# Transformer step kernel: residual loads on another queue, rotations, tables, casts and final norms at other places, and a denser preparation in the global loop

## What was changed

The loads of XO move from SyncE's queue to GpSimd's (seven of a block before the load of XBF, one after it). The loads of the tables move to ScalarE's queue. The loads of XF are issued in slots 8 and 14, not both in slot 2. The casts of the second layer's W1 on GpSimd's queue start a step earlier and wait for the W1 matmuls of the step, as do its other loads up to step 6. The rotations run one slot earlier. In the core of a step ScalarE makes the last norms' factors two exponentials later, and VectorE defers the additions and norms of one stretch of groups (XO and statistics) behind the product of OU and the reciprocals. In the global loop the pieces of preparation lie in the first 85% of the loop, the last one at 92%.

```diff
--- before.py
+++ after.py
@@ -342,7 +342,10 @@
 
 def merge(a, b):
 
-    pos = [((i + 0.5) / len(a), 0, x) for i, x in enumerate(a)]
+
+    pos = [((i + 0.5) / len(a) * 0.85, 0, x) for i, x in enumerate(a)]
+    if a:
+        pos[-1] = (0.92, 0, a[-1])
     pos += [((i + 0.9) / len(b), 1, x) for i, x in enumerate(b)]
     return [x for _, _, x in sorted(pos, key=lambda y: y[0:2])]
 
@@ -412,8 +415,11 @@
     pool_w2(k, e, 0)
     for g in range(-1, NATT):
 
-        if 1 <= g <= 6:
-            for d in range((g - 1) * 2, min(DCH, g * 2)):
+        if 0 <= g <= 6:
+
+            e.wait_ge(s("w1m"), HCH * (g + 1))
+        if 0 <= g <= 5:
+            for d in range(g * 2, min(DCH, g * 2 + 2)):
                 pool_w1(k, e, 1, d)
         if g == 6:
             e.wait_ge(s("qk"), 8 * NW)
@@ -421,11 +427,16 @@
             pool_qkv(k, e, 1)
             e.wait_ge(s("wo"), 4 * NW)
             pool_wo(k, e, 1)
+        if g >= NW:
+            for j in range(7):
+                pool_xo(k, e, 8 * (g - NW) + j)
         if g + 2 < NATT:
 
             e.wait_ge(s("wo"), 4 * (g + 2))
             e.wait_ge(s("xs3"), 48 * (g + 2))
             pool_xbf(k, e, g + 2)
+        if g >= NW:
+            pool_xo(k, e, 8 * (g - NW) + 7)
         if g == 7:
 
             e.wait_ge(s("w2m"), 8 * NW)
@@ -494,6 +505,17 @@
     e.wait_ge(s("b2s"), 16)
     e.dma_start(out=k.W2R[HLAST:HLAST + 3, (HCH - 1) * DM:HCH * DM],
                 in_=k.scr_b2[:, 16 * l:16 * (l + 1), :].rearrange("a p c -> a (p c)")).then_inc(s("c2"), 16)
+
+
+def pool_xo(k, e, m):
+
+    s = k.s
+    n, half = divmod(m, 2)
+    if m >= 2:
+        e.wait_ge(s("xoa"), m - 1)
+    e.dma_start(out=k.XO[:, half * 512:(half + 1) * 512],
+                in_=k.scr_x0[n * 128:(n + 1) * 128, half * 512:(half + 1) * 512]
+                ).then_inc(s("xol%d" % half), 16)
 
 
 def pool_xbf(k, e, a):
@@ -525,7 +547,7 @@
                 e.dma_start(out=k.scr_a[l, 0:1, :].rearrange("o (p c) -> (o p) c", p=32), in_=k.ZROW[:, :]
                             ).then_inc(s("zs"), 16)
         if t == 24:
-            sp_tables(k, e, 0)
+            load_tables(k, e, 0)
         e.wait_ge(s("gap"), t + 1)
         c = (t % GRING) * DM
         e.dma_start(out=k.scr_x0[t * 128:(t + 1) * 128, :], in_=k.XG[:, c:c + DM]
@@ -578,7 +600,7 @@
                         ).then_inc(s("w1l%d" % sl), 16)
 
 
-def sp_tables(k, e, a):
+def load_tables(k, e, a):
 
     s = k.s
     w = a % NW
@@ -602,19 +624,6 @@
                 ).then_inc(s("xfl%d" % (n % 2)), 16)
 
 
-def sp_xo(k, e, m):
-
-    s = k.s
-    n, half = divmod(m, 2)
-    if m >= 64:
-        return
-    if m >= 2:
-        e.wait_ge(s("xoa"), m - 1)
-    e.dma_start(out=k.XO[:, half * 512:(half + 1) * 512],
-                in_=k.scr_x0[n * 128:(n + 1) * 128, half * 512:(half + 1) * 512]
-                ).then_inc(s("xol%d" % half), 16)
-
-
 def sp_block_out(k, e, f, sb):
 
     s = k.s
@@ -624,9 +633,6 @@
         e.wait_ge(s("xf"), 2 * n + 2)
         e.dma_start(out=k.scr_x1[n * 128:(n + 1) * 128, :], in_=src).then_inc(s("xfs%d" % (n % 2)), 16)
     else:
-        m = 2 * (n - 32)
-        sp_xo(k, e, m + 2)
-        sp_xo(k, e, m + 3)
         e.wait_ge(s("fin"), n - 31)
         e.dma_start(out=k.out[(n - 32) * 128:(n - 31) * 128, :], in_=src).then_inc(s("xfs%d" % (n % 2)), 16)
     if sb < 2:
@@ -638,14 +644,8 @@
     f, a = g, g + 1
     ffn, att = f >= 0, a < NATT
     for c in range(HCH):
-        if att and a > 0 and c == 0:
-            sp_tables(k, e, a)
-        if ffn and c == 2:
-            sp_xf(k, e, 4 * f)
-            sp_xf(k, e, 4 * f + 1)
-        if f == NW and c == 3:
-            sp_xo(k, e, 0)
-            sp_xo(k, e, 1)
+        if ffn and c in (8, 14):
+            sp_xf(k, e, 4 * f + (c - 8) // 6)
         if ffn and c % 2 == 1:
             sp_w1(k, e, f * DCH + c // 2 + 2)
     if att:
@@ -1111,6 +1111,8 @@
 def act_slot(k, e, a, c):
     s = k.s
     w = a % NW
+    if c == 0 and a > 0:
+        load_tables(k, e, a)
     if c == 1:
         for j, b in ((0, 6), (2, 4)):
             e.wait_ge(s("tr"), 4 * a + j + 1)
@@ -1181,6 +1183,8 @@
             if f >= NW and grp % 2 == 1:
                 act_last(k, e, f, grp // 2)
 
+    late = [fill_at(i) for p, i in order]
+
     for pos, (p, i) in enumerate(order):
         n = p * nt + i
         lo = 0 if w > 0 else 128 * i
@@ -1192,8 +1196,10 @@
         e.activation(k.AEX[:, (tb + n) % 3, :, lo:512], src[:, :, lo:512], AF.Exp).then_inc(s("ex"), 1)
         if p > 0 and i == 2:
             sums(p - 1)
-        last_norms(fill_at(i))
-    last_norms(3)
+
+        if pos >= 2:
+            last_norms(late[pos - 2])
+    last_norms(late[-2] + late[-1] + 3)
     sums(3)
     last_norms(23)
     last_norms(6)
@@ -1427,10 +1433,10 @@
             e.wait_ge(s("av"), tile_base(a))
         e.tensor_copy(k.VL[:, (w % 2) * 4 + t, :, 0:3:2, :],
                       k.ps(4 + c % 2).rearrange("p (a h d) -> p a h d", h=2, d=64)).then_inc(s("ve"), 1)
-    if 8 <= c <= 11:
-        rotate(c - 8)
-    if 16 <= c <= 19:
-        rotate(c - 12)
+    if 7 <= c <= 10:
+        rotate(c - 7)
+    if 15 <= c <= 18:
+        rotate(c - 11)
     if 3 <= c <= 6:
         sums(c - 3)
     if 11 <= c <= 14:
@@ -1552,8 +1558,12 @@
     last = len(order) - 1
     outs(3)
     gather(3)
-    outs(12)
+    ended = fill.done(12)
+    for grp in ended:
+        dve_out(k, e, f, grp)
     over_sums(3)
+    for grp in ended:
+        dve_last(k, e, f, grp)
     outs(11)
     residual(0, last + 1)
     residual(1, last + 2)
```

## What the kernel has to compute

```python
x = layernorm(x + global_attention(x))           # 1 head of 64, causal, 4096 tokens
x0 = x
for l in range(2):
    q, k, v = split(shift_token(x) @ wqkv[l])    # 8 heads of 64
    q, k = rotary_xpos(l2norm(q) * qs, l2norm(k) * ks)
    x = x + local_attention(q, k, v) @ wo[l]     # windows of 512, and the one before
    h = layernorm(shift_token(x)) * lg + lb
    a, g = split(h @ w1[l] + b1)                 # 1024 -> 2 x 2730
    x = x + (a * gelu(g)) @ w2[l] + b2           # 2730 -> 1024
out = layernorm(x0 + x)
```

## The kernel as it stood

| | before |
|---|---|
| time, median of 3 runs | 3233.16 us |
| the profiled execution, its own time | 3227.91 us |
| its span on the slowest core (core 2) | 3226.3 us |
| spans of all cores | 3183.2 to 3226.3 us |
| mean granted TensorE clock, core 2 | 0.963 of full speed |
| TensorE (PE) busy | 2872.0 us, 89% |
| VectorE (DVE) busy | 1669.9 us, 52% |
| ScalarE (ACT) busy | 1305.3 us, 40% |
| GpSimd (POOL) busy | 224.0 us, 7% |
| share of the chain that ended last: PE, DVE, DMA, ACT | 60%, 14%, 8%, 6% |
| of it, the loads of XO and of W1X | 3%, 4% |

### Profiler output for the unedited kernel

One profiled execution on the slowest core, in us unless ns is written; L12 is line 12 of the kernel. 1 busy time (PEld: TensorE's weight loads), 2 busy tenths in 40 slices (PEclk: granted clock), 3 DMA queues, 4 the chain that ended last, 5 costly groups with the idle time before them and its releaser, 6 DMA issues.

```text
span 3226.3 us, 47317 instructions; the slowest of 8 cores (3183.2 to 3226.3 us)
## 1 busy us (share of the span) xinstructions
PE 2872.0 (89%) x14797; PEld 1302.2 (40%) x15088; DVE 1669.9 (52%) x2959; ACT 1305.3 (40%) x1942; POOL 224.0 (7%) x257
## 2 busy tenths in 40 slices
PE   5767579999999999999899898989989898989998
PEld 3322234444444444444344343434344343434443
DVE  4676635454554536354445356464545555464543
ACT  3545434344343534353534244343524334343521
POOL 6341100000000000000000100000000000000000
PEclk8898689999999999999999999999999999999999
DMA  6699743746555554636563754334353534335353
GB/s 145 161 158 159 152 124 120 169 128 153 136 141 136 144 137 137 141 128 157 139 164 127 189 151 120 126 111 163 110 167 117 158 115 125 132 113 163 114 170 107
DMA packets 240545, 452.28 MB, mean 140 GB/s; under 512 B 75526, under 2 KB 125062, under 8 KB 240304
## 3 DMA queue, kind: packets, MB, share of 16 engines
q1 hardware_dynamic: 157392, 371.91, 35.1%
q0 software_dynamic: 70608, 59.75, 15.3%
q10 hardware_dynamic: 12304, 17.58, 1.9%
HBM read 408.00 MB, written 106.27 MB: 159 GB/s over the span
## 4 chain that ended last, share of the span: by engine, by line
PE 60%; DVE 14%; issue 9%; DMA 8%; ACT 6%; ACTq 1%; DVEq 1%; SPq 1%; POOL 0%; POOLq 0%
PE ps L718 14%; PE ps L717 13%; PE ps L741 11%; PE ps L760 9%; DMA sb_W1X<-scr_w 4%; DMA sb_XO<-scr_x 3%; PE ps L859 3%; PE ps L896 3%; ACT sb_AEX L1192 2%; PE ps L872 2%; DVE sb_MXT L1661 1%; DVE sb_T L1387 1%; DVE sb_RAW L1381 1%; DVE sb_U L1331 1%; DVE sb_OU L1513 1%
## 5 line engine op out<-in xcount | busy, mean ns | idle before, releaser
L718 PE MATMUL ps<-sb_H,sb_W1X 128*128 128x512 bf16 x2688 | 1031.2, 384 | 28.6 <-DVE sb_U L1331 18.5
L717 PE MATMUL ps<-sb_H,sb_W1X 128*128 128x512 bf16 x2532 | 971.0, 384 | 36.4 <-DMA sb_W1X<-scr_w 33.2
L741 PE MATMUL ps<-sb_W2R,sb_U 128*128 128x512 bf16 (+1 forms) x2709 | 682.7, 381 | 10.4 <-issue 6.8
L1331 DVE SCALAR_TENSOR_TENSOR sb_U<-ps,sb_CP,sb_GEL 128x512 bf16<-128x512 f32 x352 | 261.8, 748 | 813.9 <-ACT sb_GEL L1090 813.7
L1090 ACT ACTIVATE sb_GEL<-ps,sb_CP 128x512 f32<-128x512 f32 x352 | 241.0, 687 | 809.5 <-PE ps L718 795.0
L717 PEld LDWEIGHTS ps<-sb_H,sb_W1X 128*128 128x128 bf16 x2688 | 265.6, 99 | 375.7 <-issue 82.1
L718 PEld LDWEIGHTS ps<-sb_H,sb_W1X 128*128 128x128 bf16 x2688 | 265.6, 99 | 308.2 <-issue 13.6
L741 PEld LDWEIGHTS ps<-sb_W2R,sb_U 128*128 128x128 bf16 (+1 forms) x2816 | 243.7, 98 | 358.9 <-issue 137.8
L760 PE MATMUL ps<-sb_QKVW,sb_HT 128*128 128x512 bf16 x1533 | 362.6, 380 | 6.5 <-ACT sb_HT L1117 6.1
L1192 ACT ACTIVATE sb_AEX<-ps 128x1024 bf16<-128x1024 f32 (+3 forms) x312 | 299.3, 987 | 86.7 <-PE ps L872 85.9
L1546 DVE TENSOR_TENSOR sb_AEX<-sb_AEX,sb_MASK 128x256 bf16<-128x256 bf16 (+1 forms) x312 | 112.3, 363 | 280.6 <-ACT sb_AEX L1192 278.8
(11 more groups left out here) (131 smaller groups left out, 2771.6 us busy)
## 6 DMA issues: line engine op xcount, KB each, us to landing
sb_W1X<-scr_w SPq DMA_DIRECT2D x160, 1024.0 KB, 5.3
sb_XR<-scr_x SPq DMA_DIRECT2D x64, 512.0 KB, 7.7
scr_a<-sb_XR SPq DMA_DIRECT2D x64, 512.0 KB, 5.1
sb_XF<-scr_a SPq DMA_DIRECT2D x64, 512.0 KB, 7.7
scr_w<-w POOLq DMA_DIRECT2D x40, 512.0 KB, 33.9
sb_XG<-x SPq DMA_DIRECT2D x32, 512.0 KB, 10.2
scr_x<-sb_XG SPq DMA_DIRECT2D x32, 512.0 KB, 9.7
sb_XBF<-scr_x POOLq DMA_DIRECT2D x64, 256.0 KB, 9.1
```

The source lines that it names most:

```text
L717: e.matmul(k.ps(b), k.W1X[:, w0:w0 + 128], rhs, start=(dc == 0), stop=(dc == DC - 1))
L718: i = e.matmul(k.ps(b + 1), k.W1X[:, w0 + 2048:w0 + 2176], rhs, start=(dc == 0), stop=(dc == DC - 1))
L741: i = e.matmul(k.ps(4 + half), k.U[0:rows, c * 512 + sb * 128: c * 512 + (sb + 1) * 128], k.W2R[0:rows, c * DM + half * 512: c * DM + (hal ...
L1331: e.scalar_tensor_tensor(out=k.U[0:wd, c * 512:(c + 1) * 512], in0=k.ps(2 * (c % 2), 512, wd), scalar=k.cp("b1a%d_%d" % (f // NW, c), wd), ...
```

## Measured

Run time went down by 3.7%.

The kernel after took 3113.77 us (median of 4 runs, lowest 3110.15), before 3231.56; the ratio is 0.9634, 95% interval 0.9612 to 0.9656. That is 118 us less.

The account below looks back on a forecast made before the run. The prediction took TensorE to bound the kernel where the change acts. Its terms summed to 84 us, of which it took 72 because some would reappear as other waits, giving 3161 us, range 3125 to 3205.

Parts of the forecast that it names:

- The stall at a second-layer step's start: End of second-layer steps: late last XO pair delays U, and W1X queues behind stores; going almost wholly gives 47 us.
- the shifted XF loads: Loads of XF issued in other slots: a smaller term, set by judgement at 4 us.
- The term for the last norms: Norms no longer holding up ScalarE's exponentials: a third of the 33.7 us of waits behind them, 11 us.
- the product of OU: Product of OU and the reciprocals put ahead of the final norms: 6 us, by judgement.
- The casts: Strongest contrary case: W1 casts and XO loads on GpSimd's queue hold XBF up 10 us at some 15 steps; 3299 us.
- Rotations: Rotations one part earlier should remove most of the 17.8 us of waits for QK: 12 us.
- The global loop: Global loop: the last row gets a gap but the maxima before it are squeezed; 4 us, by judgement.
- The discount: Some waits will reappear as others, so of the 84 us sum only 72 are taken.

## Looking back

### Why the prediction was wrong in size though right in direction

**The main cause.** The kernel takes 3113.8 us instead of 3231.6 (ratio 0.963) because three separate holdups of TensorE went, and no single one is most of it. Measured each alone, on the mean span of the cores (of cores 0 to 3 for the norms and for the loads put back): the loads of the residual XO on GpSimd's queue 35 us (put back into the changed kernel they cost 39); the last norms out of the way of ScalarE's exponentials, with the product of OU ahead of a stretch of norms on VectorE, 31 us; the casts of the second layer's W1 away from the start of a first-layer step 21 us. Tables and XF loads add 6 to the casts. The sum of these is 93 us of the 106 by which the mean span fell.

**The stall at a second-layer step's start was seen rightly, and its size was wrong.** The prediction read from the chain that the last XO pair, behind four stores on SyncE's queue, lands late, that VectorE stands still and writes U late (the write that empties the bank which TensorE's next W1 matmuls need), and that TensorE waits; it put 47 us on it, adding 33.2 us of waits for W1X and 18.5 for U. With only the XO loads moved the kernel gained 35. The step that failed is taking all waits for W1X (the first feed-forward weights) for this stall's: 23.0 of the 33.2 us lie in steps 1 to 6 of the first layer, which has no XO, 9.6 in step 8, and under 1 in steps 9 to 14, where the stall stands. Asking for the waits of each step apart would have shown it. In step 8 GpSimd's queue converts the second layer's W2 beside the loads (22 DMAs on core 3), and SyncE's first three W1X loads took 14 to 21 us to land; with the XO loads alone moved the step fell by 6.7 us, with casts, tables and XF alone by 8.8, and in the kernel after 0.4 to 4.0 us of its wait are left. On the other side the stall was larger than its two named waits: the transposes of XBF waited behind the same late VectorE (18.2 us on that core, 3.3 to 14.2 on the others; the prediction has 4 for it, as the gain of the shifted XF loads), and they ran at a lower clock. TensorE's transposes of XBF at such a start in the kernel before, and slices around them:

```profile
2378.30 3.25 PE L790 MATMUL ps<-sb_IDB,sb_XBF 128*128 128x128 bf16 x32 [3.39 <-DVE sb_XF L1453]
...
2375.00:2380.00 5.00, 1.70 (x20) 1.73 (x21) 3.99 (x6) 0.00 (x0) 0.00 (x0) 0.87 0.39 116
2380.00:2385.00 5.00, 2.40 (x19) 1.79 (x18) 2.98 (x6) 4.52 (x7) 0.00 (x0) 0.79 0.71 237
2385.00:2390.00 5.00, 5.00 (x25) 2.26 (x24) 1.54 (x4) 1.24 (x3) 0.00 (x0) 1.00 1.04 369
```

TensorE is idle for 3.39 us before these transposes and 2.60 us behind them, and the granted clock of the two slices is 0.87 and 0.79, which is part of the time at 1.2 GHz and the rest at 2.4; in the next slice it is 1.00 again. The 32 transposes took 3.25 us, in the kernel after 1.95. In steps 9 to 14 of core 3 the same 5232 matmuls took 1004 us of busy time before and 992 after, at a clock of 0.99 and 1.00; these 12 us were in no term of the sum. The Trainium skill, "TensorE: Matmul & The Clock Gate", Part 1, says that idleness puts the array back to 1.2 GHz and that activity releases it; this trace agrees, by the 0.87 and 0.79 beside 1.00.

**The term for the last norms was the worst sized.** The prediction gave a third of the 33.7 us behind the exponentials, 11, and by judgement 6 for the product of OU (whose result OT had TensorE wait 12.2 us). Alone, this part gained 31 us: in six second-layer steps of one core the first wait fell from 24.5 to 4.6 us and the second from 8.0 to 1.2. "A third" rested on no row. The first layer is the yardstick that was there: it runs the same exponentials without last norms and waits 0.8 us a step, the second layer about 4, so some three quarters and not a third of the wait were the norms'. Between two exponentials of each of three steps looked at, ScalarE idled for 4.48 us for a statistic, to do 0.20 us of work; moved two exponentials later it found the statistic ready and idled for under 0.05.

**The casts were taken only as a danger, and they gave 21 us.** The prediction feared that casts ahead of XBF would hold it up by 10 us a step. The transposes of XBF wait for nothing in the kernel after (XBF landed after 7.9 us in the median, before 9.1). What it missed is what the casts did where they were: issued just before a step starts, they kept the DMA engines busy at a share of 1.09 while its first W1X loads ran (0.55 without), and TensorE waited 2.2 to 6.6 us for W1X in each of six steps on core 2 (7 to 23 us in sum on the eight cores). The rival, that SyncE's queue was late by tables and XF loads in front of the W1X load, fell: with the casts alone moved these waits are gone on every core, and the loads are issued no earlier in the step. The Trainium skill, "DMA: Bandwidth & Descriptors", section "Issuing engines are not separate DMA queues", says that DMAs from all issuing engines end on the same 16 engines and interleave; the trace agrees, as GpSimd's casts slowed SyncE's loads (16.6 and 14.6 us for the first two of a step, 6.0 and 4.8 once they were away). The same section says that another issuing engine saves only the time to issue, which is usually small. Here moving the XO loads gained 35 us, and the issue itself was not what it saved: the first half of the last pair no longer stood behind the four stores and was issued 6 us earlier, and the second half, issued at the same time, took 8.2 us to land and not 11.2.

**Rotations: the wait went, and the gain did not show alone.** 12 us were forecast; with the rotations alone the ratio was 0.998 (0.995 to 1.001). In the whole change the wait for QK is gone as well, and steps 1 to 5 take 167.3 us against 168.0 with casts, tables and XF alone; that this 0.7 us a step is the rotations' is likely, but was not measured by itself.

**XF loads: 4 us forecast.** Tables, XF and casts together gained 6 us more than the casts alone, in step 8 (186.8 to 177.7 us), while steps 9 to 14 gained nothing.

**The global loop: 4 us forecast, 3 us lost.** Until block 0's feed-forward begins, the changed kernel needs 438.8 us against 435.7 (439.3 over eight cores in the second kernel that has the denser order, 433.4 to 435.7 in all that have the old one). The rotations of step -1 lie there too, but moved alone they leave it at 434.9, and the other parts alone leave it at 433.4 to 435.0. That the denser order costs this is concluded from these rows; it was not measured alone, and single cores of one kernel lie up to 14 us apart there. The waits for the last maximum, from which a gain was expected, are still there: 13.2 to 17.2 us on the eight cores, before 14.3 to 14.6.

**Why the sum missed, and why the terms did not.** The terms came to 84 us, and measured alone they come to 90, because their errors cancel, which is luck:

| term | forecast | measured alone |
|---|---|---|
| XO loads away from SyncE's queue | 47 | 35 |
| last norms, and the product of OU ahead of them | 11 + 6 | 31 |
| rotations | 12 | none that shows |
| W1 casts | 0 | 21 |
| XF loads (measured with the tables) | 4 | 6 |
| global loop | 4 | -3 (concluded) |

After that the sum was cut from 84 to 72 because some waits would come back. This step failed too: it rested on no row, and little came back. The discount alone does not put the time outside the range, for 84 us would still be 3149. Together the parts gave 106 us of mean span, 16 more than the 90; some 11 of these 16 lie in steps 8 to 14. And the metric, the slowest core, gained 12 us more than the mean: before, the cores' spans ran from 3183 to 3226 us, after from 3092 to 3109. So of the 46 us between 72 and 118, the terms make 6, the discount 12, the parts together 16 and the slowest core 12. Why the 16 us need all parts, and why the cores lie closer, was not isolated.

### What to carry to other kernels

Split every wait by stage before giving it to a cause, and use the stage that lacks the suspect as the yardstick: the first layer showed both that W1X had a second cause and what the exponentials' wait is without norms. Take a discount only from a row that shows a wait coming back. An engine's tiny instruction, or a DMA in a queue, that waits for something late blocks all that stands behind it; look for the long idle in front of short work. Bulk traffic on another queue can be the reason why a load is late, so place it where no load has a deadline.

### What was not expected of the hardware

Four casting DMAs (512 KB each as counted, 28 to 34 us to landing in the median) beside the loads of 1 MB W1X tiles stretched the first of these from 6.0 to 16.6 us, although they came from another queue. A load of 256 KB behind four stores of 512 KB and another 256 KB load on one queue took 11.2 us to land in the median, and 8.2 us when it was issued at the same time from a queue without the stores. And short gaps of TensorE cost twice: where it idled for 3.39 and 2.60 us, the granted clock of the slices was 0.87 and 0.79, and the 32 transposes between took 3.25 us, not 1.95.
